# A two-layer graph network on one core: the weight product by node, a shorter inverse root, joined runs of turned tiles and a last batch in three parts

## The chip, the cores and the metric

The kernel runs on one core of a Trainium2 chip. The metric is the device time of one execution in microseconds, lower is better. Three runs gave a median of 897.16 us.

## What is computed

There are 8 graphs (batches b) of N = 2048 nodes with C = 64 features, all in float32; adj is [8, 2048, 2048], 128 MB, U is [2048, 16].

```python
A = sigmoid(U @ U.T)
K = 0.5 * (adj + adj.T) * A                 # per batch
d = rsqrt(max(K.sum(-1), 1e-12))
x = layernorm(x + w_scale * d * (K @ (d * x)))
x = layernorm(x + adj.T @ (x @ weight) + bias)
```

The kernel takes the weight behind the sum: (adj.T @ x) @ weight. Both layernorms are over the 64 features.

## The kernel before

Nodes are cut into 16 tiles of 128 (T = 16, P = 128). Row m of adj, [128, 2048], lies in SBUF in `rows`; there is room for 16 rows and 6 spare ones (EARLY). A *chunk* is up to four 128x128 tiles of the lower triangle of K, within four columns of tiles; 40 chunks make a batch. A chunk is built in place: PE turns the tiles of the upper triangle (L422), DVE adds them (`add`, L751), PE makes U U' in bfloat16 parts (`gate_chunk`, L440), ACT takes the sigmoid (L643), DVE multiplies (`multiply`, L759). Only the lower triangle of K exists; where the product needs a tile above it, PE turns four tiles (`turn_k`, L480) and ACT copies them to one of six buffers kt (KT = 6, L672). Tiles within a diagonal block are turned into `rows`.

A batch has three stages on PE:

- **closing** (`close_build`, L590): column sums of K. POOL adds rows 1 to 13 into `shared` (L398), PE reduces that by a product with ones (L449) and adds rows 14 and 15 directly (BY_ONES = 2, L454); it turns the sums (L466), and DVE makes the degrees, d by `inverse_root` (L736, three rounds, 11 dependent instructions) and z = d x (L793). PE turns the tiles of the diagonal blocks, and one piece of the window stands behind the closing.
- **mix** (`mix_batch`, order by hand in `mix_plan`, L71): 32 rows ("rows", phase, list) of products with z (`product`, L498; a row is two halves of 64 columns in the array, two records each, so four records of 512 columns), groups of three turned tiles ("turn"), the previous batch's weight product ("weight": `times_weight`, L563; ACT copy L657; "turn_out": L570), chunks 0 to 3 of the next batch ("chunk"), and where SP may load adj again over K ("free": `load_again`, L349). The weight product has the weight as the loaded operand and the [128, 512] sums moving; its result is copied and turned back tile by tile. After phase 0 ("leave", "turn_y") `norm0` (L799) makes x1 of half the nodes, after phase 1 of the rest.
- **window** (`window_plan`, L119): 32 pieces (`piece`, L538, L551; four records of 512 columns) sum adj' x1 in ps_o; after ten pieces (LEAD), groups of three chunks of the next batch stand between pieces, followed by as many pieces as BEHIND says. A row of the next batch is loaded (`load_next`, L352) when the piece that reads the old row is done; the order of rows is SPREAD. Chunk 12 is the first that needs row 8, and stands behind piece 14.

SP issues all of these loads on one queue in program order: the next batch's rows 0 to 5 at the end of the window, the store of the batch before, the reloads of the mix in four steps (24 loads), then rows 6 to 15 of the next batch. PE, ACT, DVE and POOL work each in program order; DVE runs `norm1` (L838) of the batch before at the start of a mix. Three banks hold turned tiles, so the turn of entry e waits for the copy of entry e - 3 (L476).

After the last batch's mix, PE lays the pieces by half of the nodes h: early rows for h = 0 and 1, late rows for 0 and 1; the weight product of h = 0 lies in the last quarter. `norm1` then runs once for each half, on 8 tiles, with a store of 256 KB each.

The mix as it was written:

```python
("rows", 0, [8, 9, 10]),
("weight",), turn((3, 1), (2, 2), (3, 2)), ("turn_out",),
("rows", 0, [11, 12, 4]),
turn((2, 3), (3, 3), (2, 4)),
```

## Time and profile before

| | |
|---|---|
| median of 3 runs (lowest, highest) | 897.16 us (893.23, 903.63) |
| profiled execution | 896.71 us |
| its span, first to last instruction | 894.8 us |
| PE busy | 846.4 us, 95% |
| mean granted TensorE clock | 0.987 |
| moved by DMA | 227.57 MB, 254 GB/s over the span |

The profile has one row for each matmul instruction (a record); a float32 product has two. Starts are from the first instruction of the span. PE's busy time counts overlapped records once; how fast records follow one another is read from the chain, where runs of the same line are merged with their count.

### The profile page before, as it was taken

What the parts mean: (1) busy time and instruction counts of PE and PEld (TensorE: products, weight loads), DVE (VectorE), ACT (ScalarE), POOL (GpSimd) and SP (SyncE); (2) the same over time, 40 slices, a digit from 0 to 9 for tenths busy, and PEclk for the clock granted to TensorE, in tenths of its full rate; (3) what the DMA queues carried; (4) which work ended last, traced back from release to release, by engine and by line L of the source; (5) the groups of instructions that cost most, each with busy time, mean ns of one, the idle gap of its engine ahead of it and who ended that gap; (6) DMA issues with size and microseconds to landing.
All of it is one profiled execution on the core that took longest, in us unless ns stands there. A gap on an engine that the chain in (4) does not pass through costs nothing.

```text
span 894.8 us, 13528 instructions
## 1 busy us (share of the span) xinstructions
PE 846.4 (95%) x4832; PEld 414.3 (46%) x4832; DVE 588.0 (66%) x1633; ACT 329.4 (37%) x678; POOL 225.8 (25%) x150
## 2 busy tenths in 40 slices
PE   4779989999999999999999999999999999999994
PEld 3445434554454444554444544545445544454431
DVE  4981478665896377963788548965589637885336
ACT  4443323442334423443234333344134442344300
POOL 1740037100570007500173004800066000740000
PEclk8999999999999999999999999999999999999997
DMA  8980977469866697468974699846985669730831
GB/s 335 420 311 12 354 292 278 148 233 368 330 220 248 224 373 267 159 282 262 377 278 127 256 352 341 266 185 225 374 292 195 283 229 369 273 118 22 324 147 25
DMA packets 79778, 227.57 MB, mean 254 GB/s; under 512 B 38624, under 2 KB 38752, under 8 KB 63328
## 3 DMA queue, kind: packets, MB, share of 16 engines
q1 hardware_dynamic: 79264, 226.65, 69.7%
q8 instruction: 39, 0.64, 0.3%
q14 instruction: 27, 0.22, 0.1%
q10 hardware_dynamic: 448, 0.07, 0.0%
HBM read 222.50 MB, written 4.19 MB: 253 GB/s over the span
## 4 chain that ended last, share of the span: by engine, by line
PE 84%; DMA 7%; DVE 6%; issue 2%; SPq 1%; DVEq 0%
PE ps_a L498 26%; PE ps_o L551 23%; PE ps_t L480 8%; DMA rows<-in_adj 7%; PE ps_t L422 7%; PE ps_c L422 4%; PE ps_a L440 3%; PE ps_c L480 3%; PE ps_v L440 2%; PE ps_o L563 2%; PE ps_c L454 2%; DVE rows L759 1%; PE ps_c L449 1%; PE ps_v L535 1%; PE ps_o L422 1%
## 5 line engine op out<-in xcount | busy, mean ns | idle before, releaser
L398 POOL TENSOR_TENSOR shared<-shared,rows 128x128 f32<-128x128 f32 (+3 forms) x144 | 225.1, 1563 | 567.4 <-ACT shared L696 493.6
L551 PE MATMUL ps_o<-rows,xs 128*64 128x512 f32 x1024 | 244.3, 604 | 0.0
L643 ACT ACTIVATE ps_a<-ps_a 128x512 f32<-128x512 f32 (+3 forms) x195 | 93.8, 519 | 256.1 <-PE ps_a L440 256.1
L498 PE MATMUL ps_a<-rows,shared 128*64 128x512 f32 x640 | 176.2, 598 | 4.3 <-DVE shared L793 4.3
L751 DVE TENSOR_TENSOR rows<-rows,ps_t 128x512 f32<-128x512 f32 (+3 forms) x195 | 111.8, 607 | 24.5 <-PE ps_t L422 24.2
L551 PEld LDWEIGHTS ps_o<-rows,xs 128*64 128x64 f32 x1024 | 64.7, 137 | 123.4 <-issue 123.4
L759 DVE SCALAR_TENSOR_TENSOR rows<-rows,ps_a 128x512 f32<-128x512 f32 (+3 forms) x195 | 112.0, 606 | 2.0 <-ACT ps_a L643 0.8
L422 PEld LDWEIGHTS ps_t<-ident,rows 128*128 128x128 f32 x669 | 73.0, 143 | 82.1 <-issue 57.4
L422 PE MATMUL ps_t<-ident,rows 128*128 128x128 f32 x669 | 98.0, 284 | 8.7 <-DMA rows<-in_adj 4.3
L480 PEld LDWEIGHTS ps_t<-ident,rows 128*128 128x128 f32 x640 | 69.1, 141 | 62.3 <-issue 37.2
L498 PEld LDWEIGHTS ps_a<-rows,shared 128*64 128x64 f32 x640 | 50.8, 136 | 83.3 <-issue 72.6
L498 PE MATMUL ps_a<-kt_more,shared 128*64 128x512 f32 x256 | 87.9, 603 | 0.0
L480 PE MATMUL ps_t<-ident,rows 128*128 128x128 f32 x640 | 87.0, 279 | 0.0
L816 DVE TENSOR_TENSOR square<-ps_v,d_out 128x512 f32<-128x512 f32 x16 | 11.1, 692 | 90.7 <-PE ps_v L535 90.7
L759 DVE SCALAR_TENSOR_TENSOR rows<-rows,ps_v 128x512 f32<-128x512 f32 (+2 forms) x97 | 61.0, 629 | 9.6 <-ACT ps_v L643 9.6
L751 DVE TENSOR_TENSOR rows<-rows,ps_c 128x512 f32<-128x512 f32 (+2 forms) x97 | 60.9, 627 | 4.8 <-PE ps_c L422 4.7
L672 ACT COPY kt_more<-ps_t 128x512 f32<-128x512 f32 x64 | 36.0, 590 | 70.4 <-PE ps_t L480 44.1
L440 PE MATMUL ps_a<-u_right,u_left 128*128 128x512 bf16 (+3 forms) x195 | 55.6, 356 | 6.6 <-DVE rows L759 6.3
L422 PE MATMUL ps_c<-ident,rows 128*128 128x128 f32 x349 | 55.4, 277 | 6.0 <-DMA rows<-in_adj 5.9
L643 ACT ACTIVATE ps_v<-ps_v 128x512 f32<-128x512 f32 (+2 forms) x97 | 53.2, 548 | 5.9 <-PE ps_v L440 5.9
L672 ACT COPY shared<-ps_t 128x512 f32<-128x512 f32 x64 | 34.5, 595 | 50.1 <-PE ps_a L498 42.2
L480 PE MATMUL ps_c<-ident,rows 128*128 128x128 f32 x320 | 48.1, 273 | 0.0
(97 smaller groups left out, 767.1 us busy)
## 6 DMA issues: line engine op xcount, KB each, us to landing
rows<-in_adj SPq DMA_DIRECT2D x128, 1024.0 KB, 6.9
rows<-in_adj SPq DMA_DIRECT2D x128, 512.0 KB, 7.7
rows<-in_adj SPq DMA_DIRECT2D x64, 256.0 KB, 8.3
xs<-in_x SPq DMA_DIRECT2D x8, 512.0 KB, 6.9
out<-xs SPq DMA_DIRECT2D x7, 512.0 KB, 3.8
out<-xs SPq DMA_DIRECT2D x2, 256.0 KB, 2.6
rows<-in_L_gnn_U SPq DMA_DIRECT2D x1, 128.0 KB, 2.2
weight<-in_L_gnn_weight ACTq DMA_DIRECT2D x2, 16.0 KB, 3.7
```

The source lines that it names most:

```text
L398: pool.tensor_tensor(acc, acc, rows[:, place(j, par), lo * P:hi * P], ALU.add).then_inc(acc_step, 1)
L422: last = pe.transpose(into[:, k * P:(k + 1) * P], rows[:, place(i, par), j * P:(j + 1) * P], ident[:, :])
L440: pe.matmul(gate_banks[bank(b, c)][:, 0:w], u_left[:, j * P:(j + 1) * P], u_right[:, g * CW:g * CW + w], start=True, stop=True).then_inc(g ...
L454: last = pe.matmul(ps_c[32 * g:32 * g + 32, 0:w], ones[:, :], rows[:, place(j, par), g * CW:g * CW + w], start=False, stop=(j == T - 1), s ...
L480: last = pe.transpose(turn_banks[e % 3][:, lane * P:(lane + 1) * P], rows[:, place(j, par), i * P:(i + 1) * P], ident[:, :])
L498: product = pe.matmul(ps_a[C * half:C * half + C, phase, :], z[:, i], moving, start=first, stop=True, skip_group_check=True)
L551: last = pe.matmul(ps_o[C * q:C * q + C, h, :], xs[:, par, m, :], rows[:, place(m, par), g * CW:(g + 1) * CW], start=(m == spread_order[0] ...
L563: pe.matmul(ps_o[:, h, :], weight2[:, :], ut[:, h, :], start=True, stop=True, skip_group_check=True).then_inc(o_ready, 1)
L643: act.activation(gate_banks[bank(b, c)][:, 0:w], gate_banks[bank(b, c)][:, 0:w], ACT.Sigmoid).then_inc(gate_done, 1)
L672: act.copy(to, turn_banks[e % 3][:, lane:lane + w]).then_inc(kt_done, 1)
L751: dve.tensor_tensor(k, k, turn_banks[bank(b, c)][:, 0:w], ALU.add).then_inc(sum_done, 1)
L759: dve.scalar_tensor_tensor(k, k, 1.0, gate_banks[bank(b, c)][:, 0:w], ALU.mult, ALU.mult, accum_out=row_sums[:, j, g:g + 1]).then_inc(k_do ...
```

## The change

- The weight product takes each turned 128x128 tile of the sums as the loaded operand and the weight as the moving one, so its result is already by node: 8 products of 128 columns a batch for 2 of 512, and neither the copies L657 nor the turned tiles L570.
- `inverse_root` has 9 dependent instructions instead of 11 (a first round with fitted constants, one of third order); its result is scaled by 1/ROOT_BY, which later instructions take in. The mean's scaling is joined with the subtraction.
- BY_ONES is 1: POOL also adds row 14. The last entry of BEHIND is 2: the piece that stood behind the closing stands ahead of it.
- The mix has turned tiles in runs of six. Six stand ahead of its first product ("spread_out" behind them), the others in three runs. Chunks 0 and 1 of the next batch are built together in one bank.
- The last batch's second sum is made in three parts: half 0, and two quarters of half 1 with their own banks, with weight, norm and two stores for each; the bias is added to x1 ahead of them.

```diff
+LAST_BETWEEN = 4
 SPREAD = (6, 7, 4, 5, 0, 8, 9, 10, 11, 12, 13, 14, 15, 1, 2, 3)
-BEHIND = (3, 2, 2, 2, 2, 2, 2, 1, 2, 1, 1, 1)
-BY_ONES = 2
+BEHIND = (3, 2, 2, 2, 2, 2, 2, 1, 2, 1, 1, 2)
+BY_ONES = 1
 SPAN = 2 * CHUNK
+IN_MIX = ((0, 1), (2,), (3,))
...
-ROOT_GUESS = 0x5F3759DF
-ROOT_ROUNDS = 3
-ROOT_STEPS = 2 + 3 * ROOT_ROUNDS
+ROOT_GUESS = 0x5F1FFFF9
+FIRST_AT, FIRST_BY = 2.38924456, -0.703952253
+ROOT_BY = 0.375 * FIRST_BY
+ROOT_STEPS = 2 + 3 + 4
 DEG_STEPS = 3 + ROOT_STEPS
-N0_STEPS = 8 + ROOT_STEPS
+N0_STEPS = 7 + ROOT_STEPS
 Y_READ = 1
-N1_STEPS = 7 + ROOT_STEPS
+N1_STEPS = 6 + ROOT_STEPS
+LAST_STEPS = 6 + ROOT_STEPS
+LAST_PARTS = ((0, 0, CHUNK), (1, 0, CHUNK // 2), (1, CHUNK // 2, CHUNK))
...
-    return [diagonals(0), ("spread_out",), turn((2, 0), (3, 0), (2, 1)),
-            ("rows", 0, [8, 9, 10]),
-            ("weight",), turn((3, 1), (2, 2), (3, 2)), ("turn_out",),
-            ("rows", 0, [11, 12, 4]),
-            turn((2, 3), (3, 3), (2, 4)),
-            ("rows", 1, [0, 1]), ("rows", 0, [13]),
-            turn((3, 4), (2, 5), (3, 5)), ("chunk", 0),
-            ("rows", 1, [2, 3]),
-            turn((2, 6), (3, 6), (2, 7)), ("chunk", 1),
-            ("rows", 1, [4]), ("rows", 0, [14, 15]),
-            turn((3, 7), (1, 0), (1, 1)), ("free", range(8, 16), 0, 8), ("chunk", 2),
-            ("rows", 1, [5, 6, 7]),
-            turn((1, 2), (1, 3), (3, 8)), ("chunk", 3),
-            ("rows", 0, [0, 1, 5, 6, 7, 2, 3]), ("leave", 0),
+    return [diagonals(0), turn((2, 0), (3, 0), (2, 1)), turn((3, 1), (2, 2), (3, 2)), ("spread_out",),
+            ("rows", 0, [8, 9, 10, 11]), ("weight",),
+            ("rows", 0, [12, 4]), ("rows", 1, [0, 1, 2]),
+            turn((2, 3), (3, 3), (2, 4)), turn((3, 4), (2, 5), (3, 5)), ("chunks", [0, 1]),
+            ("rows", 0, [13, 14, 15]), ("rows", 1, [3, 4, 5]),
+            turn((2, 6), (3, 6), (2, 7)), turn((3, 7), (1, 0), (1, 1)), ("free", range(8, 16), 0, 8), ("chunks", [2]),
+            ("rows", 0, [5]), ("rows", 1, [6, 7]), ("rows", 0, [0, 1]),
+            turn((1, 2), (1, 3), (3, 8)), turn((3, 9), (3, 10), (3, 11)), ("chunks", [3]),
+            ("rows", 0, [6, 7, 2, 3]), ("leave", 0),
             ("free", [4, 5, 6, 7], 0, 8), ("free", [0, 1, 2, 3], 0, 4),
             diagonals(8), ("turn_y",), ("norm", 0),
-            ("rows", 1, [15, 8, 12]),
-            turn((3, 9), (3, 10), (3, 11)),
-            ("rows", 1, [13, 14]), ("free", [12, 13, 14, 15], 8, 16),
+            ("rows", 1, [15, 8, 12, 13, 14]), ("free", [12, 13, 14, 15], 8, 16),
             ("rows", 1, [9, 10, 11]), ("leave", 1), ("norm", 1)]
...
+        last_banks = [ps_o[:, 0, :], ps_o[:, 1, :], ps_t[:, 0, :]]
         def since(b, c):
             return c if b == 0 else c - FIRST
+        def ahead(c):
+            return [k for some in IN_MIX if c in some for k in some if k < c]
+        def together(b, c):
+            return max([c] + [some[-1] for some in IN_MIX if c in some]) if since(b, c) < 0 else c
+        def banked(banks, b, c):
+            w = P * len(chunks[c][2])
+            lane = P * sum(len(chunks[k][2]) for k in ahead(c)) if since(b, c) < 0 else 0
+            return banks[bank(b, c)][:, lane:lane + w]
...
-            for h in range(G // 2):
-                tiles = slice(h * T // 2, (h + 1) * T // 2)
-                sp.wait_ge(out_ready, B + h)
-                sp.dma_start(out_tiles[B - 1][:, tiles], xs[:, 0, tiles]).then_inc(stored, 16)
-            sp.wait_ge(stored, 16 * (B + 1))
+            for part, (h, lo, hi) in enumerate(LAST_PARTS):
+                sp.wait_ge(out_ready, B + part)
+                for q in range(2):
+                    tiles = slice(h * HALF + CHUNK * q + lo, h * HALF + CHUNK * q + hi)
+                    sp.dma_start(out_tiles[B - 1][:, tiles], xs[:, 0, tiles]).then_inc(stored, 16)
+            sp.wait_ge(stored, 16 * (B - 1 + 2 * len(LAST_PARTS)))
...
                 elif since(b, c) < 0 and c > 0:
-                    pe.wait_ge(sum_done, NCH * b + c)
+                    if not ahead(c):
+                        pe.wait_ge(sum_done, NCH * b + c)
...
-                    elif step[0] == "chunk" and b < B - 1:
-                        build_chunk(b + 1, (b + 1) // 2, 1 - par, step[1])
-                        gate_chunk(b + 1, step[1])
-                    elif step[0] in ("weight", "turn_out") and spread_before:
+                    elif step[0] == "chunks" and b < B - 1:
+                        for c in step[1]:
+                            build_chunk(b + 1, (b + 1) // 2, 1 - par, c)
+                        for c in step[1]:
+                            gate_chunk(b + 1, c)
+                    elif step[0] == "weight" and spread_before:
                         for h in range(G // 2):
-                            (times_weight if step[0] == "weight" else turn_out)(b - 1, h)
+                            times_weight(b - 1, h)
...
             def times_weight(b, h):
                 pe.wait_ge(u_out, 2 * b + h + 1)
                 pe.wait_ge(const_in, 64)
-                pe.matmul(ps_o[:, h, :], weight2[:, :], ut[:, h, :], start=True, stop=True,
-                          skip_group_check=True).then_inc(o_ready, 1)
-            def turn_out(b, h):
-                pe.wait_ge(o_out, 2 * b + h + 1)
                 for k in range(CHUNK):
-                    last = pe.transpose(ps_o[:, h, k * P:(k + 1) * P], ut[:, h, k * P:(k + 1) * P], ident[:, :])
+                    last = pe.matmul(ps_o[:, h, k * P:(k + 1) * P], ut[:, h, k * P:(k + 1) * P], weight2[:, :],
+                                     start=True, stop=True, skip_group_check=True)
                 last.then_inc(f_ready, 1)
...
-            early = [n for n, (m, _) in enumerate(pieces) if m < HALF]
-            late = [n for n, (m, _) in enumerate(pieces) if m >= HALF]
-            order = [[n for n in some if pieces[n][1] == h] for some in (early, late) for h in range(G // 2)]
-            for part, some in enumerate(order):
-                for k, n in enumerate(some):
-                    piece(B - 1, B // 2 - 1, 1, n)
-                    if part == 0 and k == 1:
-                        turn_y(B - 1, PHASES - 1)
-                    if part == 3 and k == 1:
-                        times_weight(B - 1, 0)
-                    if part == 3 and k == 3:
-                        turn_out(B - 1, 0)
-            times_weight(B - 1, 1)
-            turn_out(B - 1, 1)
+            def last_piece(m, n):
+                h, lo, hi = LAST_PARTS[n]
+                pe.wait_ge(x1_ready, PHASES * (B - 1) + m // HALF + 1)
+                pe.wait_ge(adj_in[place(m, 1)], loads(m, B - 1, B // 2 - 1, 2))
+                for q in range(2):
+                    g = 2 * h + q
+                    last = pe.matmul(last_banks[n][C * q:C * q + C, 0:(hi - lo) * P], xs[:, 1, m, :],
+                                     rows[:, place(m, 1), g * CW + lo * P:g * CW + hi * P],
+                                     start=(m == spread_order[0]), stop=(m == T - 1), skip_group_check=True)
+                if m == T - 1:
+                    last.then_inc(half_spread, 1)
+            def last_weight(n):
+                h, lo, hi = LAST_PARTS[n]
+                pe.wait_ge(u_out, 2 * (B - 1) + n + 1)
+                for k in range(hi - lo):
+                    last = pe.matmul(last_banks[n][:, k * P:(k + 1) * P], ut[:, h, (lo + k) * P:(lo + k + 1) * P],
+                                     weight2[:, :], start=True, stop=True, skip_group_check=True)
+                last.then_inc(f_ready, 1)
+            early = [m for m in spread_order if m < HALF]
+            pe.wait_ge(n1_read, 2 * (B - 1))
+            for m in early[:2]:
+                last_piece(m, 0)
+            turn_y(B - 1, PHASES - 1)
+            for m in early[2:]:
+                last_piece(m, 0)
+            for m in early[:LAST_BETWEEN]:
+                last_piece(m, 1)
+                last_piece(m, 2)
+            for m in range(HALF, T):
+                last_piece(m, 0)
+            for m in early[LAST_BETWEEN:]:
+                last_piece(m, 1)
+                last_piece(m, 2)
+                if m == early[LAST_BETWEEN]:
+                    last_weight(0)
+            for m in range(HALF, T):
+                last_piece(m, 1)
+            for m in range(HALF, T):
+                last_piece(m, 2)
+                if m == HALF + 1:
+                    last_weight(1)
+            last_weight(2)
...
+                act.wait_ge(gate_ready, NCH * b + together(b, c) + 1)
...
-            def leave_out(b, h):
-                act.wait_ge(o_ready, 2 * b + h + 1)
-                act.copy(ut[:, h, :], ps_o[:, h, :]).then_inc(o_out, 1)
...
+            for n, (h, lo, hi) in enumerate(LAST_PARTS):
+                act.wait_ge(half_spread, n + 1)
+                act.copy(ut[:, h, lo * P:hi * P], last_banks[n][:, 0:(hi - lo) * P]).then_inc(u_out, 1)
...
             def inverse_root(link, inv, v, fix):
                 bits = inv.bitcast(I32)
                 link(dve.tensor_scalar(bits, v.bitcast(I32), 1, None, ALU.logical_shift_right))
                 link(dve.tensor_scalar(bits, bits, -1, ROOT_GUESS, ALU.mult, ALU.add))
-                for _ in range(ROOT_ROUNDS):
-                    link(dve.scalar_tensor_tensor(fix, v, -0.5, inv, ALU.mult, ALU.mult))
-                    link(dve.tensor_tensor(fix, fix, inv, ALU.mult))
-                    link(dve.scalar_tensor_tensor(inv, fix, 1.5, inv, ALU.add, ALU.mult))
+                link(dve.tensor_tensor(fix, v, inv, ALU.mult))
+                link(dve.tensor_tensor(fix, fix, inv, ALU.mult))
+                link(dve.scalar_tensor_tensor(inv, fix, -FIRST_AT, inv, ALU.add, ALU.mult))
+                link(dve.scalar_tensor_tensor(fix, v, FIRST_BY * FIRST_BY, inv, ALU.mult, ALU.mult))
+                link(dve.tensor_tensor(fix, fix, inv, ALU.mult))
+                link(dve.scalar_tensor_tensor(fix, fix, -10.0 / 3.0, fix, ALU.add, ALU.mult))
+                link(dve.scalar_tensor_tensor(inv, fix, 5.0, inv, ALU.add, ALU.mult))
...
-                link(dve.tensor_scalar(n0_mean[:, :], n0_mean[:, :], 1.0 / C, None, ALU.mult))
-                link(dve.tensor_tensor(xv, xv, n0_mean[:, :].unsqueeze(2).to_broadcast([P, HALF, C]), ALU.subtract))
+                link(dve.scalar_tensor_tensor(xv, n0_mean[:, :].unsqueeze(2).to_broadcast([P, HALF, C]), -1.0 / C, xv,
+                                              ALU.mult, ALU.add))
...
+            def last_norm(n, h, lo, hi):
+                step = [0]
+                size = 2 * (hi - lo)
+                def link(ins):
+                    step[0] += 1
+                    ins.then_inc(last_step, 1)
+                    dve.wait_ge(last_step, 1 + LAST_STEPS * n + step[0])
+                def by_half(a):
+                    return a.rearrange("p (q k) c -> p q k c", q=2)
+                def by_tile(a):
+                    return a.unsqueeze(2).to_broadcast([P, size, C]).rearrange("p (q k) c -> p q k c", q=2)
+                xv = xs[:, 0, h * HALF:(h + 1) * HALF, :].rearrange("p (q k) c -> p q k c", q=2)[:, :, lo:hi, :]
+                f = last_banks[n][:, 0:(hi - lo) * P].rearrange("p (k q c) -> p q k c", q=2, c=C)
+                mean, var, inv, fix = [a[:, 0:size] for a in (n1_mean, n1_var, n1_inv, n1_fix)]
+                sq = by_half(square[:, 0:size])
+                dve.wait_ge(f_ready, 2 * (B - 1) + n + 1)
+                link(dve.tensor_tensor(xv, xv, f, ALU.add))
+                link(dve.tensor_reduce(mean.rearrange("p (q k) -> p q k", q=2), xv, AX_X, ALU.add))
+                link(dve.scalar_tensor_tensor(xv, by_tile(mean), -1.0 / C, xv, ALU.mult, ALU.add))
+                link(dve.tensor_tensor(sq, xv, xv, ALU.mult))
+                link(dve.tensor_reduce(var.rearrange("p (q k) -> p q k", q=2), sq, AX_X, ALU.add))
+                link(dve.tensor_scalar(var, var, 1.0 / C, LN_EPS, ALU.mult, ALU.add))
+                inverse_root(link, inv, var, fix)
+                dve.scalar_tensor_tensor(xv, xv, ROOT_BY, by_tile(inv), ALU.mult, ALU.mult).then_inc(out_ready, 1)
...
-                    if step[0] == "chunk" and b < B - 1:
-                        add(b + 1, 1 - par, step[1])
-                        multiply(b + 1, 1 - par, step[1])
+                    if step[0] == "chunks" and b < B - 1:
+                        for c in step[1]:
+                            add(b + 1, 1 - par, c)
+                        for c in step[1]:
+                            multiply(b + 1, 1 - par, c)
...
-            for h in range(G // 2):
-                tiles = slice(h * T // 2, (h + 1) * T // 2)
-                norm1_first(B - 1, 1, h, 0)
-                norm1(B - 1 + h, 0, tiles)
+            dve.tensor_tensor(xs[:, 0], xs[:, 1], bias_b[:, :, :].to_broadcast([P, T, C]), ALU.add).then_inc(last_step, 1)
+            dve.wait_ge(last_step, 1)
+            for n, (h, lo, hi) in enumerate(LAST_PARTS):
+                last_norm(n, h, lo, hi)
```

## Rows read from the trace of the kernel before

**Rows 1.** The page: busy time of each engine, share of the span, instructions

```profile
PE 846.4 (95%) x4832; PEld 414.3 (46%) x4832; DVE 588.0 (66%) x1633; ACT 329.4 (37%) x678; POOL 225.8 (25%) x150
```

**Rows 2.** The chain that ended last, in order of time: start us, us, what, records

```profile
58.49 0.69 DVE rows L751
...
380.48 0.45 PE ps_v L466 x4
...
384.21 2.79 PE ps_a L498 x12
387.01 1.92 PE ps_o L563 x4
...
390.23 0.87 PE ps_o L570 x8
391.11 2.73 PE ps_a L498 x12
393.83 1.02 PE ps_t L480 x8
...
412.91 6.16 PE ps_a L498 x28
...
442.44 5.72 DMA rows<-in_adj
...
482.01 1.07 PE ps_c L449 x8
483.08 1.71 PE ps_c L454 x12
```

**Rows 3.** Waits of PE over the run: us in total, times, longest us

```profile
PE ps_c L422 <- DMA rows<-in_adj: 5.9, 7, 2.4
...
PE ps_a L498 <- DVE shared L793: 4.3, 8, 1.5
```

**Rows 4.** Stretches: us, busy (x instructions) of PE PEld DVE ACT POOL, clock, DMA share, GB/s

```profile
26.00:40.00 14.00, 9.80 (x63) 6.25 (x63) 13.42 (x39) 6.42 (x13) 10.77 (x7) 1.00 1.01 420
...
130.60:134.00 3.40, 3.40 (x11) 1.02 (x11) 2.60 (x7) 1.56 (x3) 0.69 (x1) 0.50 0.03 12
407.60:429.40 21.80, 21.80 (x121) 9.91 (x121) 9.51 (x26) 7.43 (x17) 0.00 (x0) 1.00 0.93 306
429.40:442.40 13.00, 13.00 (x68) 5.06 (x66) 9.32 (x27) 2.69 (x4) 0.00 (x0) 1.00 1.04 413
```

**Rows 5.** The load of row 7 of a next batch: line L305, 433 to 435 us

```profile
L305 SPq DMA_DIRECT2D rows<-in_adj x1: 328/328/328, 433.8 to 433.8; - x1
...
DMA to landing us min/median/max: 11.9/11.9/11.9
```

**Rows 6.** Groups by line and shape: count, busy us, mean ns, idle before

```profile
L480 PEld LDWEIGHTS ps_t<-ident,rows 128*128 128x128 f32 x640 | 69.1, 141 | 62.3 <-issue 37.2 <-ACT kt_more L672 19.5 <-ACT rows L672 5.7
...
L570 PE MATMUL ps_o<-ident,ut 128*128 128x128 f32 x64 | 8.6, 274 | 0.7 <-ACT ut L657 0.7
...
L672 ACT COPY kt_more<-ps_t 128x512 f32<-128x512 f32 x64 | 36.0, 590 | 70.4 <-PE ps_t L480 44.1 <-PE ps_a L498 26.4
...
L398 POOL TENSOR_TENSOR shared<-shared,rows 128x1024 f32<-128x1024 f32 x48 | 113.7, 2368 | 32.4 <-DVE rows L759 30.1
...
L793 DVE TENSOR_TENSOR shared<-xs,d 128x256 f32<-128x256 f32 x32 | 11.4, 419 | 0.3
```

**Rows 7.** Timeline of POOL: its last six additions of one batch

```profile
465.64 11.64 POOL L398 TENSOR_TENSOR shared<-shared,rows 128x1024 f32<-128x1024 f32 x6 [0.77 <-DVE rows L759]
```

**Rows 8.** Timeline of the last batch's end: PE, then DVE

```profile
849.70 1.89 PE L551 MATMUL ps_o<-rows,xs 128*64 128x512 f32 x8
...
876.58 0.69 DVE L835 TENSOR_TENSOR xs<-xs,ps_o 128x512 f32<-128x512 f32 x1 [16.62 <-PE ps_o L570]
...
890.91 0.17 DVE L744 SCALAR_TENSOR_TENSOR n_inv<-n_fix,n_inv 128x8 f32<-128x8 f32 x1
891.11 0.69 DVE L859 TENSOR_TENSOR xs<-xs,n_inv 128x512 f32<-128x512 f32 x1
```

65 lines of the change are left out of this document (26 added, 39 removed).

## The prediction

> **What bounds the kernel now.** I read the page first, then the stretches, the chain, the waits, and the timelines of two engines. TensorE (PE) is busy for 846 of 894.8 us [rows 1], so time goes only where PE's work or its few waits go. Eight batches follow one another, 105 to 106 us each for the middle ones; every batch has a mix (products with z, tiles turned for them), a window (pieces of the second product, and between them the chunks of the next batch's K) and a closing (sums, degrees). The reader should take three prices from the chain [rows 2]. A product record of 512 columns costs 0.215 us in a run (28 in 6.16), and four of them are one row or one piece, 0.86 us. A full-array record of 128 columns costs 0.109 us (8 in 0.87). And each change between the two kinds costs about 0.15 us: 12 product records take 2.73 instead of 2.58, and 8 turned tiles behind a product take 1.02 instead of 0.87. A full-array group between products thus costs 0.3 us beside its work.
>
> PE's waits are small but say what is near: 8 waits for z, 4.3 us in all, 1.5 in batch 0 and about 0.4 in each later one; and 7 waits for rows of the next batch, 5.9 us in all, the longest 2.4 [rows 3]. Behind the second stand the DMA engines: between the first reload in the mix and the tenth microsecond of the window they are busy at 0.93 to 1.04 of their time [rows 4], and row 7 of the next batch, issued at 433.8, lands after 11.9 us [rows 5], at 445.7, when row 8 (issued at 442.4 behind a piece) is already queued. The transposition that needs row 8 starts at 448.2 after a wait. So the way from the first reload (407.6) to the use of row 8 is 40.6 us of nearly unbroken transfers.
>
> **Weight product.** Before, a mix has 4 records of 512 columns at full array (1.92 us with the change of kind), two copies on ACT and 8 turned tiles (0.87), 2.79 together [rows 2]. After, 8 products of a turned 128x128 tile with the weight: two records each, 16 records. No trace row is a real 128x128x128 f32 product; the nearest are the turned tile of the same shape, 0.109, and the 512-column record of L563, 1.71/4 = 0.43, a quarter of which is 0.107. I take 0.109: 1.74 + 0.15 = 1.9 us, so 0.89 less. From both sides: never below 0.107; above, a record with nothing overlapped, its load of 0.14 and its own 0.27 [rows 6], 0.41. The two copies vanish from ACT, which costs nothing, as PE had other tiles to turn then.
>
> **Joined runs.** From the first product of a mix to the first reload (384.2 to 407.6, 23.4 us) the old plan has 14 rows, 15 turned tiles of four records, 5 full-array groups; the new one 15 rows, 12 tiles, 3 groups, since three tiles went ahead of the first product. That is +0.86, -12 x 0.109 = -1.31, -2 x 0.32 = -0.64, and with the weight -0.89: 2.0 us less in each of batches 1 to 7. Batch 0 has no weight group; 5 groups become 2: +0.86 - 1.31 - 0.96 = -1.4. From the first reload to piece 0 there are 18 rows and three groups before, 17 and two after: -1.2 us. The six-tile runs lean on three banks and ACT: a copy takes 0.59 alone [rows 6], four turned records 0.44; the fourth tile is due 1.46 after the run began and its bank is free at 0.15 + 0.44 + 0.1 + 0.59 = 1.3; I put 0.1 us for the sixth. All six kt buffers that a run refills were read by rows ahead of it.
>
> Chunks 0 and 1 share a bank, and chunk 1 no longer waits for chunk 0's add. They come 13 us behind the first product while norm1 ends at about 16, but only chunk 2, 8 us later, waits for their sums. Nothing is queued that long behind DVE.
>
> **Closing.** Dropping row 14 from the sums by ones takes 8 of 16 records, 0.85 of 1.71 us [rows 2]. The piece that stood behind the closing now stands ahead of it and takes 0.86. So the sums end when they did; DVE, whose last product with the gate came 1.6 us after they began, still arrives in time. POOL gets two additions, 2.37 us [rows 6] and three quarters of that, 4.2 us: its last six took 11.64 us from 465.64 on [rows 7], to 477.3, so now 481.5, against a start of the sums at 482.0 before and 482.9 after. In batch 0 it ends about 59.2, when the last add ends too (58.49 + 0.69); there the sums by ones gain only about 0.5, because three gate products of 0.6 follow on DVE, to 61.1.
>
> Behind the turned sums a chain of small DVE instructions makes z: 3.3 us to the first product. The new root has 9 steps for 11, and steps follow at 0.20 [rows 8]: 2.9. PE used to lay a piece, 16 turned records and a wait of 0.4 beside it, 3.28 in all; now 28 turned records, 3.05 plus 0.15 for the copies: 3.2. The wait goes, and the closing is 0.1 shorter in batches 1 to 7. In batch 0, where PE had only 16 records to lay there and waited 1.5, the closing ends 0.6 us earlier with the sums' share.
>
> The Trainium skill (TensorE: Matmul & The Clock Gate, Part 4) says of turned tiles that the full clock "doesn't engage for transpose-mode". Here the trace disagrees: between 26 and 40 us PE ran only turned tiles and short gate products, 9.8 of 14 us, with a granted clock of 1.00, the 2.4 GHz level [rows 4]. By the page's rule the joined runs would lose time; rival 4 gives it.
>
> **What the transfers give back.** The reloads and their bytes are the same. A mid batch would reach piece 0 of the window 1.2 us sooner after the first reload, but row 6's reload and row 8 come off a queue that is full from that reload on. Row 8's place in time is then fixed by it: the wait of 0.2 to 2.4 us grows by up to 1.2. Bounds: 0, if the queue has slack the trace does not show (one window had no wait at all), and 1.2. I take 1.2 in all 7 windows, since six of the seven had a wait, one of them two. In the last batch no row of a next one is loaded and piece 0 came without a wait; there the 1.2 us are kept.
>
> norm0 is seven steps over 512 columns at 0.72 and 13 small ones at 0.205, 7.7 us; it loses one small step (the mean's scaling) and two of the root and becomes 7.1, while the rows beside it shrink from 8.6 to 7.0: even, hence 0. All other gains of DVE lie beside PE.
>
> **Tail.** Before: piece 0 at 849.7, last multiply ends at 891.8: 42.1 us; there DVE normalises two halves in a row from 876.6 on, 7.6 us each [rows 8]. After, counted from piece 0: 20 piece units for part 0 with the turned y, 17.9; one more unit, the weight of part 0 (8 records, 1.2): 19.9. DVE on 8 tiles: 7.6 less the bias, now added earlier (0.73), one scaling and two root steps (0.61): 6.3, to 26.2. Part 1's weight is through at 27.4. A 4-tile part costs five links at 0.42 + 0.04 = 0.46 (0.42 by the product of 256 columns [rows 6]), ten small ones at 0.205, one last of 0.42: 4.8, to 32.2; part 2 was ready at 31.2 and ends at 37.0. Gain 5.1. Each of the last stores is half as large but there are two; I take the same 3 us to the end of the span. If records of 256 columns cost more than half of 512, it shows here: 64 records at 0.107 are 6.9 us, so 10% dearer is 0.7.
>
> **Sum**, against the profiled execution, 896.7 us (span 894.8 and 1.9 around it), which lies 0.5 under the median of 897.2 of three runs: closings 7 x 0.1 + 0.6 = 1.3; mixes up to the reload 7 x 2.0 + 1.4 = 15.4; last batch to piece 0 1.2; tail 5.1; windows 0. Together 23.0: 873.7, say 874 us.
>
> **Rivals.** (1) The queue has slack and the windows keep the 1.2 us: 7 x 1.2 = 8.4 more, 865. For it: one window without a wait, 306 GB/s while reloads run against 413 later [rows 4], so the transfers need not be at a limit in bytes. Against: six waits, and the 11.9 us landing. 0.26. (2) The longer waits also lower TensorE's clock: after the one wait of 2.4 us the granted clock was 0.50, the 1.2 GHz level, for 3.4 us [rows 4], which costs half of these, 1.7. In six further windows: 10 us, 884. Other waits, up to 1.2 us, had no such fall; they would now be up to 2.4. 0.16. (3) The other side: weight loads of the small products are not hidden. The place is the 16 records of the weight product; at 0.41 instead of 0.109 us, 0.30 x 16 x 7 = 34 us, 907 and slower than before. Against it: turned tiles, each with its own full load of 0.14 us [rows 6], run at 0.109. It decides from a record of about 0.109 + 23/112 = 0.31 us; with the load alone exposed, 0.25, it gives 890. 0.05. The Trainium skill (same page, Part 3, The mechanism) lets loads overlap "only when row_grp differs", which speaks for this rival; by that rule turned tiles would need 0.25 too, and the trace shows 0.109. (4) The clock falls in the closing, where 40 turned records now stand together: 40 x 0.107 x 8 = 34 us, 908. Against it the stretch from 26 to 40 us. 0.03.
>
> **How the numbers follow.** The forecast has 0.50, the rivals 0.26, 0.16, 0.05 and 0.03. The range runs from just under (1) to just over (2), 864 to 885, and leaves out (3) and (4). About 1% can be told from no change: below 888 is faster, 0.92; within 1%, half of (3) and some noise, 0.04; slower 0.04.
>
> **What would show it.** Right: 16 records of the weight product in about 1.9 us; no wait for z in mid batches; 21.3 us from first product to first reload; waits for row 8 of 1.4 to 3.6 us; last multiply 37 us after piece 0. Wrong: those waits as before (then 865), weight records over 0.15 us, a granted clock under 1 in the mixes, or POOL's last addition ending after PE is ready for the sums.

## The result, and the profile after

The changed kernel takes 868.7 us, the median of four runs (868.0 to 870.3), against 898.6 (893.2 to 903.6, four runs) for the kernel before: a ratio of 0.971 [0.967, 0.975] (the two medians by themselves give 0.967). Forecast were 874 us and a range of 864 to 885. Of all executions in this document one, of the last pair of edits below, was in the chip's slower state, and its numbers leave it out. The profiled execution took 868.2, with a span of 866.4 and a granted clock of 0.998.

The page, busy time of each engine [rows 1 before]:

```profile
PE 828.6 (96%) x4864; PEld 421.4 (49%) x4864; DVE 573.2 (66%) x1557; ACT 314.6 (36%) x663; POOL 259.4 (30%) x166
```

PE lost 17.8 us of work, while the span lost 28.4. So some ten of them are idle time of PE that went too; the sums below, stage by stage, show where. The start of a stage was read from the timelines of PE and of SP's queue, in all eight batches of both kernels.

Stage (us, summed over the batches) | before | after | forecast change | measured change
--- | --- | --- | --- | ---
start to first product of batch 0 | 66.86 | 66.42 | -0.6 | -0.4
first product to first reload, 8 batches | 183.9 | 171.0 | -15.4 | -12.9
first reload to piece 0 (8), and piece 0 to the sums by ones (7) | 546.2 | 542.6 | +4.8 | -3.6
sums by ones to turned sums, 7 batches | 25.5 | 19.4 | -6.0 | -6.0
turned sums to first product, 7 batches | 27.3 | 26.8 | -0.7 | -0.5
piece 0 of the last batch to the end | 45.1 | 40.1 | -5.1 | -5.0
sum | 894.8 | 866.4 | -23.0 | -28.4

The third line holds the moved piece (+6.0) and, in the forecast, the windows that give back what the mixes save. The chain that ended last, in order of time, one mix and one window of after [rows 2 before]: start us, us, what, records.

```profile
370.13 0.44 PE ps_v L480 x4
...
373.87 3.58 PE ps_a L512 x16
377.45 1.98 PE ps_o L576 x16
379.43 4.44 PE ps_a L512 x20
383.88 1.02 PE ps_t L494 x8
384.90 0.44 PE ps_c L494 x4
385.34 0.95 PE ps_t L494 x8
386.28 0.49 PE ps_c L494 x4
...
429.70 6.13 DMA rows<-in_adj
435.88 0.66 PE ps_c L436 x4
...
470.31 1.00 PE ps_c L463 x8
471.30 0.83 PE ps_c L468 x5
```

The reader should see three things. The weight product is 16 records in 1.98 us, with no turned tiles behind it. A run of six turned tiles is four links, 1.02 + 0.44 + 0.95 + 0.49 = 2.90 us. And the one DMA link of the window is still there, behind row 8's load. Waits of PE [rows 3 before]: us in total, times, longest.

```profile
PE ps_c L436 <- DMA rows<-in_adj: 4.0, 7, 1.1
PE ps_t L436 <- DMA rows<-in_adj: 2.8, 4, 0.8
...
PE ps_c L463 <- POOL shared L411: 1.5, 1, 1.5
...
PE ps_o L565 <- DVE xs L858: 0.9, 5, 0.2
```

The waits for z are gone. The waits for row 8 didn't grow: by the timeline six of the seven are for it, 0.3 to 0.8 us each and 2.9 in all (before 5.6 in six), where the forecast had 1.4 to 3.6 each; the longest of the seven, 1.1, is for a later row. New are a wait of 1.5 for POOL in batch 0, in place of one of 1.3 for DVE, and five of up to 0.2 at piece 0, for norm0.

Loads of rows 7 and 8 of the next batch in the same window of after [rows 5 before]: issues (count, ns, start us), then us from issue to landing.

```profile
L317 SPq DMA_DIRECT2D rows<-in_adj x1: 328/328/328, 421.1 to 421.1; - x1
...
DMA to landing us min/median/max: 11.8/11.8/11.8
```

```profile
L317 SPq DMA_DIRECT2D rows<-in_adj x1: 328/328/328, 429.7 to 429.7; - x1
...
DMA to landing us min/median/max: 6.1/6.1/6.1
```

And rows 7 and 8 in another window of the kernel before:

```profile
L305 SPq DMA_DIRECT2D rows<-in_adj x1: 328/328/328, 222.6 to 222.6; - x1
...
DMA to landing us min/median/max: 10.8/10.8/10.8
```

```profile
L305 SPq DMA_DIRECT2D rows<-in_adj x1: 328/328/328, 231.2 to 231.2; - x1
...
DMA to landing us min/median/max: 5.3/5.3/5.3
```

There row 8 landed 3.1 to 3.2 us behind row 7 (236.5 against 233.4), in the window of after 2.9 (435.8 against 432.9).

Stretches of after, from the first reload to piece 0 and the 13 us behind it [rows 4 before]: us, busy (x instructions) of PE PEld DVE ACT POOL, clock, DMA share, GB/s.

```profile
395.50:416.63 21.13, 20.95 (x118) 9.56 (x116) 9.01 (x23) 7.06 (x18) 0.00 (x0) 1.00 0.91 319
416.63:429.63 13.00, 13.00 (x66) 5.16 (x68) 8.81 (x24) 2.56 (x4) 0.00 (x0) 1.00 1.04 413
```

The DMA engines are about as busy as before (0.91 for 0.93, and 1.04 in both), and the reads come a little faster in the first of the two (319 GB/s for 306). The tail of after, PE and then DVE [rows 8 before]:

```profile
826.25 1.08 PE L636 MATMUL ps_o<-rows,xs 128*64 128x512 f32 x4 [0.47 <-DMA rows<-in_adj]
...
857.68 0.71 PE L646 MATMUL ps_t<-weight,ut 128*128 128x128 f32 x4 [0.47 <-ACT ut L760]
```

```profile
854.50 0.42 DVE L916 TENSOR_TENSOR xs<-xs,ps_o 128x256 f32<-128x256 f32 x1 [1.30 <-PE ps_o L646]
...
859.12 0.41 DVE L916 TENSOR_TENSOR xs<-xs,ps_t 128x256 f32<-128x256 f32 x1
...
863.38 0.42 DVE L923 SCALAR_TENSOR_TENSOR xs<-xs,n_inv 128x256 f32<-128x256 f32 x1
```

From one part's first link to the next part's are 4.62 us (forecast 4.8), and the last multiply ends at 863.8, 37.5 us behind piece 0 (forecast 37.0). The 0.5 on top comes ahead of that: the norm of the second part begins 28.2 us behind piece 0, for 27.4. The wait of 0.47 for ACT's copy in front of the last weight costs nothing, since that weight ends at 858.4 and DVE takes it up at 859.1.

### The profile page after: what moved, and what is told of

Its sections match the earlier page's. It is cut to its first block, busy times and chain, and to the rows that moved or that the text cites. A ratio compares the mean times of both kernels' runs of the same rounds, so it can differ in the third digit from the quotient of the medians.

```text
span 866.4 us, 13545 instructions
## 1 busy us (share of the span) xinstructions
PE 828.6 (96%) x4864; PEld 421.4 (49%) x4864; DVE 573.2 (66%) x1557; ACT 314.6 (36%) x663; POOL 259.4 (30%) x166
## 4 chain that ended last, share of the span: by engine, by line
PE 80%; DMA 10%; DVE 6%; issue 2%; SPq 1%; POOL 1%; ACT 0%; POOLq 0%; DVEq 0%
PE ps_a L512 21%; PE ps_o L565 21%; DMA rows<-in_adj 10%; PE ps_t L494 9%; PE ps_t L436 7%; PE ps_c L494 4%; PE ps_c L436 4%; PE ps_a L454 3%; PE ps_o L636 2%; PE ps_v L454 2%; PE ps_o L576 2%; DVE rows L791 1%; PE ps_c L463 1%; PE ps_v L551 1%; PE ps_o L436 1%
## 5 line engine op out<-in xcount | busy, mean ns | idle before, releaser
L411 POOL TENSOR_TENSOR shared<-shared,rows 128x1024 f32<-128x1024 f32 (+7 forms) x160 | 258.7, 1617 | 517.4 <-ACT shared L725 444.7
L565 PE MATMUL ps_o<-rows,xs 128*64 128x512 f32 x896 | 213.9, 603 | 1.3 <-DVE xs L858 0.9
L565 PEld LDWEIGHTS ps_o<-rows,xs 128*64 128x64 f32 x896 | 56.2, 136 | 110.3 <-issue 110.3
L512 PE MATMUL ps_a<-kt_more,shared 128*64 128x512 f32 x256 | 82.2, 592 | 0.0
L783 DVE TENSOR_TENSOR rows<-rows,ps_o 128x128 f32<-128x128 f32 (+3 forms) x28 | 13.0, 484 | 93.0 <-PE ps_o L436 93.0
L436 PE MATMUL ps_c<-ident,rows 128*128 128x128 f32 x349 | 55.6, 278 | 4.4 <-DMA rows<-in_adj 4.0
L849 DVE TENSOR_TENSOR square<-ps_v,d_out 128x512 f32<-128x512 f32 x16 | 11.1, 692 | 70.1 <-PE ps_v L551 70.1
L494 PE MATMUL ps_c<-ident,rows 128*128 128x128 f32 x320 | 50.2, 279 | 0.0
```

Source lines behind the costliest of these rows:

```text
L411: pool.tensor_tensor(acc, acc, rows[:, place(j, par), lo * P:hi * P], ALU.add).then_inc(acc_step, 1)
L436: last = pe.transpose(into[:, k * P:(k + 1) * P], rows[:, place(i, par), j * P:(j + 1) * P], ident[:, :])
L494: last = pe.transpose(turn_banks[e % 3][:, lane * P:(lane + 1) * P], rows[:, place(j, par), i * P:(i + 1) * P], ident[:, :])
L512: product = pe.matmul(ps_a[C * half:C * half + C, phase, :], z[:, i], moving, start=first, stop=True, skip_group_check=True)
L565: last = pe.matmul(ps_o[C * q:C * q + C, h, :], xs[:, par, m, :], rows[:, place(m, par), g * CW:(g + 1) * CW], start=(m == spread_order[0] ...
L783: dve.tensor_tensor(k, k, banked(turn_banks, b, c), ALU.add).then_inc(sum_done, 1)
```

## Experiments

The open question was the third line of the table: 8.4 us better than the forecast. Theory A is the forecast's: the queue of transfers fixes when row 8 lands, counted from the first reload, so the windows give back what the mixes save. Theory B: row 8 is issued by a piece and travels alone, so it follows the piece and all is kept. To judge them, the landing of each row 7 and row 8 was read in every window of each run, counted from piece 0 and from the first reload. Beside that each part of the change was to be priced alone. The kernel before, run beside them on the same chips, took 896.1, 895.2 and 895.9 us for the three groups of runs; every ratio is to the kernel before. Unless it is said otherwise, nothing of the computation is left out, and an edit is one to the changed kernel.

**The old order of the mix alone.**

```diff
-IN_MIX = ((0, 1), (2,), (3,))
+IN_MIX = ((0,), (1,), (2,), (3,))
...
-    return [diagonals(0), turn((2, 0), (3, 0), (2, 1)), turn((3, 1), (2, 2), (3, 2)), ("spread_out",),
+    return [diagonals(0), ("spread_out",), turn((2, 0), (3, 0), (2, 1)),
+            ("rows", 0, [8, 9, 10]),
+            ("weight",), turn((3, 1), (2, 2), (3, 2)),
```

> The changed kernel with the old order of the mix (three turned tiles a group, chunks one by one); weight product, root, closing and tail as changed. It has 4 more full-array groups in a batch, 1.3 us, less the waits of about 0.2 us that the six-tile runs have. Between the first reload and piece 0 lies a row more and a group more, about 0.7 to 1.2 us. Theory A 'row 8 of the next batch is fixed by the queue of transfers from the first reload on' (my forecast): these 0.7 to 1.2 us are then not felt in 7 windows, and the kernel takes about 4 us more than the changed one, 872 to 873, with waits for row 8 shorter than the 0.3 to 1.1 of the changed kernel. Theory B 'row 8 is set by piece 11, which frees it; the queue follows PE': all of it is felt, +9 us, 877 to 878, and the waits for row 8 stay.

880.6 us (877.8 to 882.7), ratio 0.983 [0.980, 0.986]. The way to the first reload grew by 0.80 us in each later batch (1.1 in batch 0), the one from there to piece 0 by 0.68, and the closing shrank by 0.35, since three tiles left it: 9.1 us together. PE again waits for z, in all eight batches, and for rows as before:

```profile
PE ps_a L519 <- DVE shared L832: 8.4, 8, 1.1
...
PE ps_c L443 <- DMA rows<-in_adj: 4.4, 5, 2.2
```

By theory A the windows would have been shorter by what the mix was longer, 4.8 us. They took 375.2 us in sum against 374.4 and 377.2 in two profiled executions of the changed kernel, so in sum all that the mix gains reached the end, as B has it. But the single windows don't say B. In four of the seven row 8 landed 18.0 to 18.2 us behind piece 0, sooner than in any window of the changed kernel (18.4 to 19.6), and these windows took 52.6 to 53.0 us, about 0.5 less than its median (53.4): there A's shift is seen. In the other three row 8 was late, and one of them, with a wait of 2.2 us and a granted clock of 0.5 behind it, took 56.5. This run alone doesn't decide. It also issues the store 7.3 us ahead of the first reload instead of 5.6 (5.1 in the kernel before), and what that does wasn't tried.

**The weight product alone undone** (columns, two copies on ACT, turned back).

```diff
-            ("rows", 0, [8, 9, 10, 11]), ("weight",),
+            ("rows", 0, [8, 9, 10]), ("weight",), ("rows", 0, [11]), ("turn_out",),
...
-                for k in range(CHUNK):
-                    last = pe.matmul(ps_o[:, h, k * P:(k + 1) * P], ut[:, h, k * P:(k + 1) * P], weight2[:, :],
+                pe.matmul(ps_o[:, h, :], weight2[:, :], ut[:, h, :], start=True, stop=True,
```

> The changed kernel with the old weight product in the mixes (two products of 512 columns, two ACT copies, eight turned tiles, with one row between the two parts); the tail keeps the new one. Theory 'columns and changes of kind': 1.92 + 1.02 + 0.15 = 3.1 us instead of 1.98 in 7 mixes, +7.8 us, 876 to 877. Rival 'the sixteen small records pay for their weight loads': the new form gains little, so the old one costs under 3 us more, below 872. If the windows are set by the transfers' queue alone, nothing changes in this, since the weight product stands ahead of the first reload.

878.8 us (875.4 to 883.9), ratio 0.982 [0.977, 0.986]. The chain, with both prices of the old form and the row between them:

```profile
379.81 1.91 PE ps_o L577 x4
381.72 1.01 PE ps_a L514 x4
382.73 1.02 PE ps_o L583 x8
```

The way to the first reload is 22.81 instead of 21.70: 1.11 us a batch, 7.8 in all. The rest of the difference lies in the windows (379.5 in sum), which the edit doesn't touch.

**The old root alone**: three rounds of one kind, 11 dependent steps.

```diff
-ROOT_STEPS = 2 + 3 + 4
+ROOT_GUESS = 0x5F3759DF
+ROOT_BY = 1.0
+ROOT_STEPS = 2 + 3 * 3
```

> The changed kernel with the old inverse root (three rounds, 11 dependent steps instead of 9); all else as changed. Theory 'the root sits on two paths': piece 0 of each window already waits 0.2 us for norm0 in the changed kernel, so norm0's 0.41 more shows there in full in 7 windows (2.9 us), z comes about 0.1 us late in 8 closings (0.8), and the tail has it twice behind the last part (0.8): about 4 to 5 us over the changed kernel, 872 to 873. Rival 'the root is hidden beside turned tiles and rows, as the forecast had it for norm0': only the closings and the tail, under 2 us, 870.

873.1 us (871.0 to 875.8), ratio 0.975 [0.972, 0.978]. Piece 0 comes 0.40 us later behind the first reload in mid batches, the first product 0.08 later behind the sums, and the way from piece 0 to the last multiply is 0.74 longer. In front of piece 0 stands, now longer than the 0.2 of the changed kernel:

```profile
314.33 1.94 PE L564 MATMUL ps_o<-rows,xs 128*64 128x512 f32 x8 [0.58 <-DVE xs L854]
```

So norm0 is on the path at piece 0: two steps of it, 0.40 us, come through whole.

**The closing undone**: two tiles by ones, one piece behind.

```diff
-BEHIND = (3, 2, 2, 2, 2, 2, 2, 1, 2, 1, 1, 2)
-BY_ONES = 1
+BEHIND = (3, 2, 2, 2, 2, 2, 2, 1, 2, 1, 1, 1)
+BY_ONES = 2
```

> The changed kernel with row 14 again in the sums by ones and the last piece again behind the closing (BY_ONES = 2, last entry of BEHIND 1). Theory: the sums end where they do now, but 40 turned records already cover the way to z, so the piece behind the closing adds its 0.86 us and a change of kind, 0.3, in 7 closings, +8 us; in batch 0 the two additions of POOL go, and with them the 1.5 us that PE waits for POOL, but the last add ends at the same time, so +0.4: 877. Rival 'POOL is the new limit of the closings': the old division is nearly as good, under 3 us more, below 872.

881.7 us (877.5 to 885.4), ratio 0.983 [0.979, 0.987]. The sums took 3.64 again and the way behind them 4.87 instead of 3.83, the piece and its change of kind, 1.01, on top of 28 turned records. The sums' 0.86 is what the piece no longer takes in the window, so 7 x 1.04 = 7.3 us remain. The remaining six or so of the difference must lie in the windows, which in the profiled execution are 10 us longer than the changed kernel's without that piece. One of them took 58.1 us, and its timeline and stretch show why:

```profile
453.84 0.93 PE L436 MATMUL ps_c<-ident,rows 128*128 128x128 f32 x4 [2.50 <-DMA rows<-in_adj]
```

```profile
453.80:457.20 3.40, 3.36 (x11) 1.50 (x13) 2.04 (x6) 1.46 (x3) 0.58 (x1) 0.54 0.05 17
```

One load came 2.5 us late, and behind the wait the clock was near 1.2 GHz for 3.4 us, just as in one window of the kernel before [rows 4].

**The last batch in two parts.**

```diff
-LAST_PARTS = ((0, 0, CHUNK), (1, 0, CHUNK // 2), (1, CHUNK // 2, CHUNK))
+LAST_PARTS = ((0, 0, CHUNK), (1, 0, CHUNK))
```

> The changed kernel with the last batch in two parts of 8 tiles instead of three (8, 4 and 4 tiles); PE does the same columns. The last part's copy, weight and norm are twice as wide and nothing of them lies beside PE: from piece 0 to the last multiply 38.6 us instead of 37.1, so +1.5 us, 870. Rival 'the small chained steps rule, not the width': three parts have ten more of them, 2 us, so two parts are as fast or faster, 868 or less. Read from the profile's last 45 us, since the windows alone scatter by more.

871.4 us (two runs), ratio 0.974 [0.968, 0.980], which can't be told from the changed kernel. The timeline can: piece 0 to the last multiply takes 38.3 us for 37.5, so 0.8 where 1.5 was expected, and to the end of the span 41.3 for 40.1. The third part is worth 1.1, of which 0.4 lies behind the last multiply, where it has a smaller last store.

**Twelve early rows for ten**, so that row 8 is issued sooner.

```diff
-LEAD = 10
+LEAD = 12
-BEHIND = (3, 2, 2, 2, 2, 2, 2, 1, 2, 1, 1, 2)
+BEHIND = (1, 2, 2, 2, 2, 2, 2, 1, 2, 1, 1, 2)
```

> The changed kernel with 12 pieces instead of 10 ahead of the first chunks of a window, and 1 instead of 3 behind the first group. Row 8 is asked for 2.2 us earlier against the transposition that needs it. Theory B (row 8 is set by the piece that frees it): the waits for it, 4.0 us in all, go, -3 to -4 us, 865. Theory A (set by the queue since the first reload): row 8 lands where it does, 39.8 to 40.4 us behind the first reload, and the waits stay. Rival 'DVE ends the window': chunks start 1.7 us later, DVE has about 1 us of slack at the sums, so each window gains nothing or loses up to 1 us, 868 to 875.

877.2 us (875.3 to 880.0), ratio 0.980 [0.977, 0.984], slower than any of the three theories said. The waits of PE:

```profile
PE ps_v L454 <- DVE rows L791: 8.3, 9, 1.1
...
PE ps_c L436 <- DMA rows<-in_adj: 1.4, 3, 0.8
```

The waits for rows fell from 4.0 to 1.4 us, but the windows grew to 54.3 to 55.4 us, 382.7 in sum. Every window now waits 1.1 us for DVE's gates at the same place, 16.9 us behind piece 0, where one piece instead of three stands behind the first group of chunks, so the miss is the price of that half of the edit. DVE has little room to make it good, as it is busy for 28.3 of 30 us in the later part of a window of the changed kernel already:

```profile
440.00:470.00 30.00, 30.00 (x176) 15.17 (x174) 28.29 (x78) 12.78 (x27) 24.29 (x14) 1.00 0.66 223
```

For A and B this run is the plainest. Rows 7 and 8 in one window:

```profile
L317 SPq DMA_DIRECT2D rows<-in_adj x1: 328/328/328, 528.2 to 528.2; - x1
...
DMA to landing us min/median/max: 11.5/11.5/11.5
```

```profile
L317 SPq DMA_DIRECT2D rows<-in_adj x1: 328/328/328, 535.5 to 535.5; - x1
...
DMA to landing us min/median/max: 6.7/6.7/6.7
```

Row 8 was issued 1.3 us sooner (11.7 behind piece 0 for 13.1) and landed where it did (18.7 behind piece 0 in the mean for 18.8): it took 6.6 to 7.3 us, and landed 2.4 to 2.5 us behind row 7 in all seven windows. What came sooner was its issue alone. Here the queue sets row 8, as A says, by way of row 7.

**The reloads of rows 8 to 15 released later**, to move the queue against the pieces.

```diff
-            turn((2, 6), (3, 6), (2, 7)), turn((3, 7), (1, 0), (1, 1)), ("free", range(8, 16), 0, 8), ("chunks", [2]),
-            ("rows", 0, [5]), ("rows", 1, [6, 7]), ("rows", 0, [0, 1]),
+            turn((2, 6), (3, 6), (2, 7)), turn((3, 7), (1, 0), (1, 1)), ("chunks", [2]),
+            ("rows", 0, [5]), ("rows", 1, [6, 7]), ("free", range(8, 16), 0, 8), ("rows", 0, [0, 1]),
```

> The changed kernel with the first eight reloads (4 of the 10 MB) released three rows and a chunk later, 3.1 us. Theory A (my forecast: everything from the first reload to row 8 is one full queue): row 8 lands 3.1 us later against piece 0, waits for it of 3.4 to 4.2 us in 7 windows, a fall of the clock behind each, +20 us or more, 890 or slower; row 6 makes piece 0 wait too. Theory B (row 8 follows piece 11, and the queue has slack ahead of it): row 8 lands within 1 us of where it did against piece 0, and the kernel loses only what row 6's reload makes piece 0 wait, up to 2 us in each batch.

878.6 us (876.8 to 881.1), ratio 0.982 [0.977, 0.986]. The edit shifted less than meant: the release came 1.55 us later, since two of the three rows in front of it don't count for the semaphore. Row 7's load then landed 12.1 to 12.4 us after its issue (11.8 in the mean in the changed kernel), row 8's 6.0 to 6.5 (5.7), and PE waited at piece 0 for row 6:

```profile
PE ps_c L436 <- DMA rows<-in_adj: 10.6, 12, 1.7
...
PE ps_o L565 <- DMA rows<-in_adj: 4.5, 6, 1.1
```

Piece 0 was held up too, by 0.5 us in the mean, so the queue moved by some 1.1 us against the pieces, and not by 1.55 or the 3.1 that was meant. Row 7 landed 0.4 us later behind piece 0 and row 8 0.5 later (0.2 against the second execution of the changed kernel). This is less than A has, and more than B; only the reloads of the first step were moved, 4 of 10 MB.

**Half of the reloads spread into the window**, so that nothing stands in front of row 8.

```diff
-            ("rows", 1, [15, 8, 12, 13, 14]), ("free", [12, 13, 14, 15], 8, 16),
+            ("rows", 1, [15, 8, 12, 13, 14]),
...
+                    if 2 <= n < 6:
+                        load_again(b, par, 10 + n, 8, 16)
```

> The changed kernel with the four reloads of rows 12 to 15 (2 of the 10 MB ahead of row 6) moved behind the next batch's rows 8 to 11, one each, where they are needed from 24 us after piece 0 on. If the waits of the windows come from row 7's and row 8's place in the queue: row 7 lands about 5 us earlier (7 instead of 11.7 us after its issue), row 8 at its bare 4.7 to 5.0 us, and the waits, 4.0 us in all, go: 864 to 866. Rival 'the bare time of a load rules (issue behind the piece, then 4.7 us and more), and single loads are late by chance': row 8 changes little, rows 9 to 11 have a reload in front of them and are late instead, 868 to 873.

883.6 us (880.6 to 885.7), ratio 0.985 [0.981, 0.989], slower than either theory said. Rows 7 and 8:

```profile
L317 SPq DMA_DIRECT2D rows<-in_adj x1: 327/327/327, 428.4 to 428.4; - x1
...
DMA to landing us min/median/max: 8.9/8.9/8.9
```

```profile
L317 SPq DMA_DIRECT2D rows<-in_adj x1: 328/328/328, 437.1 to 437.1; - x1
...
DMA to landing us min/median/max: 4.8/4.8/4.8
```

Row 7 took 6.8 to 8.9 us in the seven windows, and row 8, with row 7 landed before its issue or just behind it, 4.7 to 4.9: this is the bare time of a 1 MB load. The wait for row 8 is gone, but the moved reloads now stand in front of rows 9 to 12, and PE waits 19 times:

```profile
PE ps_c L440 <- DMA rows<-in_adj: 17.1, 19, 1.4
```

**The weight product later, in one group with the turned tiles.** It saves one change between the kinds of matmul.

```diff
-            ("rows", 0, [8, 9, 10, 11]), ("weight",),
-            ("rows", 0, [12, 4]), ("rows", 1, [0, 1, 2]),
+            ("rows", 0, [8, 9, 10, 11, 12, 4]), ("rows", 1, [0, 1, 2]), ("weight",),
```

> The changed kernel with the weight product moved to the end of the nine rows, directly ahead of the second run of turned tiles. One full-array group fewer in 7 mixes, 7 x 0.3 = 2.2 us, 866. Rival: norm1 starts 4.4 us later and ends about 20.7 us behind the first product; chunk 2, due at 21.2, needs the sums of chunks 0 and 1 from behind norm1 on DVE, and SP issues the store ahead of the first reload, so that the reloads start with 0.5 MB more in front, and row 6 is late by up to 1 us for piece 0: then no gain, or up to 7 us lost.

872.6 us (871.6 to 878.8), ratio 0.976 [0.972, 0.981]. The way to the first reload is 0.31 shorter, as a saved change should be. But five of the seven windows now also wait 0.1 to 1.1 us for row 6 of the next batch, 35.5 to 36.5 us behind the first reload, and the windows sum to 380.5. The later weight makes the norm behind it and the store of the previous batch later, and that store then stands just in front of the reloads. So the store was moved behind the seventh load of the window:

```diff
+                    if spread_before and n == 6:
+                        store(b - 1, 1 - par)
```

> The joined weight product of before (e9), with the store of the last batch's result moved from ahead of the reloads to behind the next batch's row 12. If the store's 0.5 MB in front of the reloads made e9's windows wait (row 6 and row 7 were late in all of them): the windows are again as in the changed kernel and the 2.2 us of the joined group are kept, 866 to 867. Rival 'norm1 ends too late for chunks 0 and 1, and so for PE': the time stays at 872.

871.3 us (865.6 to 874.3), ratio 0.971 [0.965, 0.976], the changed kernel's own, and not the 866 to 867 that was expected. The waits for row 6 went but for one of 0.1, so the reading was right, but the windows still sum to 381.9; one of them has a wait of 2.98 us with the half clock behind it, 58.3 us long. And both edits together, the late store and the spread reloads:

> Both: joined weight product with the late store, and the spread reloads. If both work as said, 2.2 and 3 to 4 us less than the changed kernel, 862 to 864; if the reloads behind rows 8 to 11 make those late, it lies with e13.

885.5 us (880.7 to 892.7), ratio 0.988 [0.981, 0.995], the slowest of all where 862 to 864 was expected: waits of 1.87, 2.31, 2.38 and 2.58 us, each with such a stretch behind it. Lastly the changed kernel again, beside these:

> The changed kernel once more, beside the three below, so that they are compared on one chip: 868 to 870 us, with windows of 53.0 to 54.2 us from piece 0 to the sums.

871.3 us (869.6 to 871.8), ratio 0.971 [0.967, 0.975]. Up to the first reload and in the closings its stages agree with those of the first execution within 0.03 us in every batch; from there to piece 0 three of eight differ by 0.2 to 0.3, and the windows sum to 377.2 for 374.4. Row 8 landed 2.4 to 2.5 us behind row 7 in five of its seven windows, much as in the first execution. No version is clearly better than the changed kernel.

## Why the prediction was right, and where it was not

**Weight product: right.** 16 records took 1.98 us for 1.90, so 0.114 a record for 0.109, and the experiment prices the edit at 1.11 us a batch. That is more than the forecast's 0.89, since its opposite has a group more. Rival 3, loads that are not hidden, is refuted by the same line: 0.41 a record would have been 6.6 us.

**Joined runs: right in kind, 0.3 short per batch.** First product to first reload takes 21.70, where 21.3 to 21.4 was forecast, a gain of 1.7 for 2.0. The weight has 0.08 of this. The rest was not isolated; nearest to it is that a run of six tiles ends by 0.95 and 0.49 for its last three, where bare records would be 0.87 and 0.44: 0.13 a run, and two runs stand there. The forecast named 0.1 for this and then left it out of its sum. Batch 0, which has no weight product, is 0.3 short as well (1.1 for 1.4).

**norm0 "even, hence 0": on the edge.** From first reload to piece 0 PE's own work fell by about 0.9, where 1.2 was forecast, and only 0.68 was felt. Piece 0 now waits up to 0.2 for norm0, and with the old root it came 0.40 later still. With the old order and the new root this stretch was 21.81, as before. So both parts of the change were needed for this 0.68: order and root each alone give less. In the last batch the gain was 0.4 for 1.2: piece 0, for which the forecast saw no wait, now waited 0.47 for a row.

**"Row 8's place in time is then fixed by it", so that the waits grow: the step that failed.** The forecast let each window give back 1.2 us, since row 8 would be held by the queue. Half of that holds. Counted from the first reload, row 7 landed at 37.2 us before and 37.3 after (medians), so with piece 0 0.68 us sooner it came 0.7 later behind the piece: 11.8 us after its issue in the mean, for 11.1. And over all runs row 8 never landed sooner than two bounds: some 4.8 us after its own issue (4.6 at the least), and some 2.45 us behind row 7 (2.4 at the least). In the changed kernel the second one rules. Row 8 landed 2.4 to 2.6 us behind row 7 in five windows, 2.7 and 2.9 in the others; with twelve early rows it did so in all seven, though it was issued 1.3 us sooner.

What failed is where the forecast put the kernel before. It read the queue from one window, with row 7 landing after 11.9 us [rows 5] and row 8 2.5 us behind it. In the other six row 7 took 10.8 to 11.6 us, and row 8 landed 3.1 to 5.5 us behind row 7, later than both bounds by 0.5 to 2.9 us. So in six of the seven windows row 8 was late there for another reason than the queue in front of it, and the shorter mix pushed the queue's bound up into that room. Row 8 took 5.7 us in the mean after its issue, for 6.1 before (5.8 without the first window); counted from the first reload, PE used it at 40.0 us for 41.1 (six windows with a wait each; 40.4 in the second execution). Thus the windows gave nothing back: leaving out the one of 56.1 us, they took 53.7 before, with the moved piece added, and 53.5 and 53.9 in the two executions of the changed kernel. What made row 8 late in the kernel before stays open. The extra time differs between executions of nearly the same windows, from 0.1 us in the mean in the changed kernel to 0.9 with the old root.

So the sum splits like this. Without the moved piece the windows changed by -4.4 us where +8.4 was forecast, 12.8 better; 3.6 of the 4.4 are one window of the kernel before, with its wait of 2.4 us and the half clock behind it [rows 3, 4], 56.1 us long for 52.2 to 53.5 in the others. From the first reload to piece 0 the change was -5.2 for -9.6, 4.4 worse; the mixes ahead of the reload are 2.5 worse, small terms 0.5. That makes the 5.4 us by which the profiled time beat the sum.

That the number came so near is in part luck: windows that were forecast 12.8 us too long stand against gains elsewhere that were forecast 7.4 too large, and the one long window of the kernel before is nothing that the change cures, since four of its variants have such windows too. The changed kernel's second group of executions, 871.3 against 895.9 for the kernel before beside it, has 24.6 us, 1.6 from the forecast's 23.0. Rival 1, 865 us, had the windows as they came out, though the queue has no slack in front of row 7; the time comes out above it because the mixes gave less.

**Closing: right.** The sums by ones are 0.86 shorter in seven batches, the way behind them 0.07. Undone, the way behind them is 1.04 longer, the piece that has no room there beside 28 turned records. POOL's last addition in batch 0, by the chain of after:

```profile
57.49 1.83 POOL shared L411
...
59.36 1.06 PE ps_c L463 x8
```

It ends at 59.3 (forecast 59.2) and sets the sums there, with the wait of 1.5 shown above; in later batches no wait for it appears. The clock stayed at 1.00 through 40 turned records in a row, which refutes rival 4, and rival 2's fall of the clock didn't come, because the waits it needs didn't.

**Tail: right**, 5.0 for 5.1; 1.1 of it is the third part, 0.7 the root. The parts are off by half a microsecond each and cancel: the last multiply comes 4.6 us sooner behind piece 0 for 5.1, and from there to the end of the span it is 2.6 us for the 3 that were taken.

## What to carry to other kernels

Before you let a full queue take back what you save, look at that queue in every batch, and compare each landing with the one in front of it: here six of seven windows said that row 8 came later than the queue made it, so there was room for a push. And issue a load sooner only if its own issue sets it; with the transfer in front still under way it gains nothing. A stage's length, measured from landmarks that both kernels have, separates edits of 0.1 us where whole runs scatter by 3; price the parts there, and use the medians only for the sum. And when you move work to cure one wait, look at what then stands closer: here a cure for the rows, and one for a change of kind, were paid for by a gate and a store.
